# Four engine orders of a software-pipelined perceiver block replaced by four others

## What was changed

```diff
--- before.py
+++ after.py
@@ -110,21 +110,21 @@
 
 
 ORDERS = {
-    "tensor": "z:2 ga2:3 s0:1 dn0:3 ga3:3 s1:1 up2:3 dn1:3 up3:3 kv:0 ga4:3 tra:0 dn2:3 up4:3 qc:0 dec:2 kt:0 ga5:3 "
-              "up5:3 xh:2 pt00:1 gr:2 pt01:1 dn3:3 pt10:1 scan:2 pt11:1 dn4:3 pv0:1 yT:2 pv1:1 dn5:3 so:2 w_pe:1 "
-              "q0:0 ao:1 trm:2 q1:0 q2:0 lg:2 ga0:2 trb:1 q3:0 bc:1 up0:2 xp:1 ga1:2 up1:2 wr:2",
-    "scalar": "a_q1:4 a_q2:4 a_xT1:5 a_pbc:5 a_q3:4 a_gt0:6 a_pxp:5 a_ge:6 a_t0:5 a_dte:5 a_t1:5 a_gt1:6 a_wr:6 "
-              "a_t2:5 a_gt2:6 a_t3:5 a_zth:5 a_e00:4 a_t4:5 a_gt3:6 a_e01:4 a_gt4:6 a_klat:3 a_xT0:3 a_e10:4 "
-              "a_e11:4 a_qc:3 a_cth:5 a_kT:3 a_gt5:6 a_dec:5 a_xh:5 a_p00:4 a_p01:4 a_p10:4 a_p11:4 a_yT:5 a_o0:4 "
-              "a_o1:4 a_sq:5 w_act:4 a_q0:3 a_xT2:5",
-    "gpsimd": "p_w4:7 p_xd:6 p_xs:6 p_w5:7 p_r3:6 p_r4:6 p_r2:5 p_r1:3 p_keep:6 p_w0:6 p_w1:6 p_w2:6 p_mk:3 p_din:5 "
-              "p_n0:4 p_n1:4 p_w3:6",
-    "vector": "w_dve:5 d_l3a:6 d_q0:4 d_l3b:6 d_x1:5 d_l2a:5 d_qa0:4 d_l2b:5 d_q1:4 d_q2:4 d_qa1:4 d_l1a:3 d_lgc:6 "
-              "d_lg0:6 d_gs0:6 d_qa2:4 d_dt0:5 d_gp0:6 d_lg1:6 d_q3:4 d_gs1:6 d_c10:5 d_qa3:4 d_l1b:3 d_c20:5 "
-              "d_c11:5 d_c30:5 d_c21:5 d_gs2:6 d_c31:5 d_mk0:4 d_c12:5 d_mx0:4 d_gp1:6 d_c13:5 d_dt1:5 d_gp2:6 "
-              "d_mk1:4 d_dt2:5 d_gs3:6 d_mx1:4 d_c22:5 d_gp3:6 d_c23:5 d_rc0:4 d_zs:5 d_c32:5 d_rot:3 d_gs4:6 "
-              "d_c14:5 d_c33:5 d_gp4:6 d_c24:5 d_c34:5 d_rc1:4 d_silu:5 d_gm:5 d_sw:5 d_gs5:6 d_gp5:6 d_y1:5 d_y2:5 "
-              "d_out:6 d_x2:5",
+    "tensor": "q1:1 lg:3 ga0:3 q2:1 up0:3 trb:2 q3:1 ga1:3 bc:2 wr:3 xp:2 up1:3 dn0:3 ga2:3 s0:1 up2:3 ga3:3 s1:1 "
+              "z:2 up3:3 dn1:3 kv:0 tra:0 ga4:3 dn2:3 up4:3 qc:0 dn3:3 kt:0 dec:2 ga5:3 up5:3 gr:2 pt00:1 xh:2 "
+              "pt01:1 dn4:3 pt10:1 scan:2 pt11:1 pv0:1 dn5:3 yT:2 pv1:1 so:2 w_pe:1 q0:0 ao:1 trm:2",
+    "scalar": "a_sq:6 a_o1:5 w_act:5 a_q0:4 a_xT2:6 a_q1:4 a_gt0:6 a_q2:4 a_ge:6 a_xT1:5 a_q3:4 a_pbc:5 a_wr:6 "
+              "a_gt1:6 a_pxp:5 a_t0:5 a_t1:5 a_t2:5 a_dte:5 a_gt2:6 a_t3:5 a_gt3:6 a_e00:4 a_e01:4 a_t4:5 a_zth:5 "
+              "a_klat:3 a_xT0:3 a_e10:4 a_e11:4 a_gt4:6 a_cth:5 a_qc:3 a_dec:5 a_gt5:6 a_kT:3 a_xh:5 a_p00:4 "
+              "a_p01:4 a_p10:4 a_p11:4 a_o0:4 a_yT:5",
+    "gpsimd": "p_xd:5 p_xs:5 p_w5:6 p_r3:5 p_r4:5 p_r2:4 p_r1:2 p_mk:3 p_w0:5 p_w1:5 p_w2:5 p_w3:5 p_keep:5 p_n0:3 "
+              "p_din:4 p_n1:3 p_w4:5",
+    "vector": "d_lgc:6 d_qa1:4 d_lg0:6 d_gs0:6 d_l1a:3 d_lg1:6 d_q2:4 d_gp0:6 d_q3:4 d_qa2:4 d_gs1:6 d_c10:5 "
+              "d_qa3:4 d_c11:5 d_c20:5 d_l1b:3 d_dt0:5 d_c21:5 d_gp1:6 d_c30:5 d_gs2:6 d_c31:5 d_c12:5 d_mk0:4 "
+              "d_mx0:4 d_gp2:6 d_dt1:5 d_mk1:4 d_c22:5 d_c13:5 d_gs3:6 d_mx1:4 d_rc0:4 d_gp3:6 d_c32:5 d_c23:5 "
+              "d_c14:5 d_c24:5 d_c33:5 d_rot:3 d_dt2:5 d_c34:5 d_gs4:6 d_gp4:6 d_rc1:4 d_silu:5 d_zs:5 d_gs5:6 "
+              "d_gm:5 d_sw:5 d_gp5:6 d_y1:5 d_y2:5 d_x2:5 d_l3a:5 d_out:6 w_dve:4 d_q0:3 d_l3b:5 d_x1:4 d_l2a:4 "
+              "d_qa0:3 d_q1:3 d_l2b:4",
 }
```

## What the kernel has to compute

```python
x = x + xattn(layernorm(x), ctx_2048, itok, ...)   # latent attention: 16 heads, mask of 9 keys, context per batch row
x = x + mamba2(layernorm(x), ...)                  # W_in, 4-tap conv, silu, scan over 64 steps, gate, rms, W_out
x = x + moe(layernorm(x), wg, w1, v1, w2)          # 32 experts of width 96, top 8, silu(g) * u
# x: (32, 64, 256) f32; ctx_2048: (32, 1601, 256) f32

# mamba2, the part that matters here
xBC = silu(conv_b + sum(xp[:, k:k+T, :] * conv_w[:, k] for k in range(4)))
xh, Bm, Cm = split(xBC)                            # 512, 64 and 64 channels
y = scan(dt, A, Bm, xh, Cm) + D * xh
y = y * silu(z)
y = y * rsqrt(mean(y * y) + 1e-5) * norm_w
```

## Baseline

| | before |
|---|---|
| median of 3 runs | 1074.29 us |
| the profiled execution's own time | 1074.58 us |
| its span in the trace | 1072.8 us |
| mean granted TensorE clock | 0.983 |
| PE (TensorE matmul) busy | 992.9 us, 93% |
| PEld (TensorE weight load) busy | 868.8 us, 81% |
| DVE (VectorE) busy | 770.2 us, 72% |
| ACT (ScalarE) busy | 383.5 us, 36% |
| POOL (GpSimd) busy | 354.7 us, 33% |
| chain that ended last, by engine | PE 63%, DVE 23%, issue 5%, DMA 3%, POOL 2%, ACT 2% |

### Its profile

One profiled execution on the slowest core, in us unless ns is written; L12 is line 12 of the kernel. 1 busy time (PEld: TensorE's weight loads), 2 busy tenths in 40 slices (PEclk: granted clock), 3 DMA queues, 4 the chain that ended last, 5 costly groups with the idle time before them and its releaser, 6 DMA issues.

```text
span 1072.8 us, 19565 instructions
## 1 busy us (share of the span) xinstructions
PE 992.9 (93%) x7286; PEld 868.8 (81%) x7286; DVE 770.2 (72%) x1639; ACT 383.5 (36%) x1138; POOL 354.7 (33%) x373
## 2 busy tenths in 40 slices
PE   6475899999999999999999999999999999999989
PEld 5453697988889797888979788898979788897878
DVE  3548496977869596886959698695958788694732
ACT  1134234433424344343433434343334434342210
POOL 1023234151423415151342415142341515223222
PEclk9987899999999999999999999999999999999989
DMA  9430000000000000000000000000000000000000
GB/s 353 178 120 20 21 2 3 26 1 27 1 27 1 8 20 2 26 2 26 2 27 1 2 26 2 26 2 27 2 1 26 1 27 1 12 2 7 1 6 6
DMA packets 13346, 28.65 MB, mean 27 GB/s; under 512 B 3425, under 2 KB 9761, under 8 KB 12577
## 3 DMA queue, kind: packets, MB, share of 16 engines
q1 hardware_dynamic: 13216, 26.94, 7.3%
HBM read 24.84 MB, written 2.10 MB: 25 GB/s over the span
## 4 chain that ended last, share of the span: by engine, by line
PE 63%; DVE 23%; issue 5%; DMA 3%; POOL 2%; ACT 2%; SPq 1%; DVEq 0%; ACTq 0%; POOLq 0%
PE ps_y L778 11%; PE ps_g L756 9%; PE ps_u L767 9%; PE ps L620 5%; PE ps L655 5%; DVE conv L1298 5%; PE ps L637 3%; PE ps L645 3%; DMA x_in<-xt 3%; PE ps L596 3%; PE ps L730 3%; DVE conv_th L1308 3%; PE ps L679 2%; PE ps L686 2%; DVE q_rotary L1201 2%
## 5 line engine op out<-in xcount | busy, mean ns | idle before, releaser
L1062 POOL TENSOR_TENSOR hT<-gu,e_wT 128x512 f32<-128x512 f32 x96 | 132.1, 1381 | 274.6 <-DVE gu L1378 170.4
L756 PE MATMUL ps_g<-xnT,w_sb 128*128 128x128 f32 x1536 | 191.4, 278 | 0.2 <-DVE gu L1370 0.2
L756 PEld LDWEIGHTS ps_g<-xnT,w_sb 128*128 128x128 f32 x1536 | 182.1, 193 | 11.3 <-issue 10.2
L767 PE MATMUL ps_u<-xnT,v_sb 128*128 128x128 f32 x1536 | 187.7, 275 | 0.0
L767 PEld LDWEIGHTS ps_u<-xnT,v_sb 128*128 128x128 f32 x1536 | 182.2, 192 | 2.0 <-issue 0.4
L778 PE MATMUL ps_y<-w_sb,hT 128*128 128x256 f32 x768 | 183.0, 382 | 0.0
L778 PEld LDWEIGHTS ps_y<-w_sb,hT 128*128 128x128 f32 x768 | 138.5, 190 | 26.7 <-issue 11.5
L1201 DVE TENSOR_TENSOR q_rotary<-ps,c_sb 32x512 f32<-32x512 f32 (+1 forms) x192 | 133.1, 693 | 25.5 <-ACT qT L869 20.0
L878 ACT ACTIVATE probs<-probs,neg_max 128x128 f32<-128x128 f32 x256 | 99.0, 394 | 64.5 <-DVE neg_max L1230 64.5
L975 ACT ACTIVATE g_th<-ps_g 128x512 f32<-128x512 f32 x96 | 56.8, 591 | 171.4 <-PE ps_g L756 168.0
L1298 DVE SCALAR_TENSOR_TENSOR conv<-xpad,p_sb,conv 128x128 f32<-128x128 f32 x240 | 108.5, 475 | 0.7
(11 more groups left out here) (150 smaller groups left out, 1446.0 us busy)
## 6 DMA issues: line engine op xcount, KB each, us to landing
w_sb<-w SPq DMA_DIRECT2D x2, 3072.0 KB, 17.6
ctx_sb<-ctxT SPq DMA_DIRECT2D x16, 256.0 KB, 3.0
v_sb<-v SPq DMA_DIRECT2D x1, 3072.0 KB, 18.2
x_in<-xt SPq DMA_DIRECT2D x16, 128.0 KB, 3.2
x_res<-xt SPq DMA_DIRECT2D x16, 128.0 KB, 2.9
w_sb<-w_o SPq DMA_DIRECT2D x1, 2048.0 KB, 9.1
out<-x SPq DMA_DIRECT2D x16, 128.0 KB, 2.8
win_sb<-w_in SPq DMA_DIRECT2D x1, 1160.0 KB, 11.4
```

What stands on the lines that cost most here:

```text
L756: ins = mm(ps_g[:, j * P:(j + 1) * P], w1_sb[:, c, g * GW + j * P:g * GW + (j + 1) * P], xnT[:, 2, c, :], start=(c == 0), stop=(c == DC - 1))
L767: ins = mm(ps_u[:, j * P:(j + 1) * P], v1_sb[:, c, g * GW + j * P:g * GW + (j + 1) * P], xnT[:, 2, c, :], start=(c == 0), stop=(c == DC - 1))
L1062: gp.tensor_tensor(hT[:, g % 2, :, :], gu[:, g % 2, :].rearrange("p (c n) -> p c n", c=GC), e_wT[:, t % 2, :].unsqueeze(1).to_broadcast([P ...
```

## Expected

TensorE was taken to bound the steady part, busy 52.28 of 54 us. Saving 1.6 us per tile in about 14 tiles, 22 us, less 2 to 3 us for new waits, gave 20 us: 1054 us, range 1045 to 1070.

## On the chip

The edit saved 1.4% of the run time.

| | before | after |
|---|---|---|
| median, us | 1073.89 (4 runs, 1073.46 to 1075.01) | 1058.99 (4 runs, 1056.62 to 1059.58) |
| ratio, with 95% interval | | 0.9858 (0.9844 to 0.9871) |
| span of the profiled execution, us | 1072.8 | 1057.3 |
| mean granted TensorE clock | 0.983 | 0.989 |
| PE / DVE / ACT / POOL busy, us | 993 / 770 / 384 / 355 | 983 / 753 / 387 / 350 |

The account below looks back on a forecast made before the run.

Parts of the forecast that it names:

- Nearly all idle time is named: Steady part: nearly all of TensorE's 3% idle time has known waits; removing 1.6 us per tile in about 14 tiles gains 22 us.
- the conv wait: At the transposes of the convolved x, TensorE waits about 1.37 us per tile for VectorE's last conv gating; expected gone.
- both query waits: At the query products TensorE waits 0.25 us for the rotation, expected covered, and 0.17 us for x1, expected to stay.
- 3.7 us of slack: Before the gated conv, TensorE gains 1.88 us of work from z and VectorE loses 1.8 us, where 1.4 is missing.
- Logits and a gate group between two query products cover the 0.25 us: Between q1 and q2, the logits and a gate group now give TensorE work during its 0.25 us wait for the rotation.
- The 0.17 us for x1 stays: At the query products, TensorE's 0.17 us wait for x1 was expected to remain after the change.
- No new wait above some tenths of a microsecond: Walking the new lists with known durations found only small new waits, allowed 2 to 3 us in all.
- Begin and end unchanged within 5 us: The kernel's ends, bound by loads, clock rise and one tile's chain of dependences, were taken as unchanged within 5 us.

## Review

### Why the prediction was right, and where its steps failed

Forecast were 1054 us, range 1045 to 1070; measured were 1059.0 us, 14.9 us less than before. The main cause of the gain is the one named: once per tile TensorE stood idle 1.37 us for VectorE's gating of the conv, and it no longer does. With three moves on VectorE and one swap on TensorE alone the kernel took 1060.7 us and 0.49 us of that wait was left; with two down groups of TensorE and one product of GpSimd moved as well it took 1053.9 us and the wait was gone. The main reason that the whole change stays 5 us above that is a branch, below.

- "Nearly all idle time is named, 1.62 us per tile, worth 22 us": confirmed, and a little small. Where the change runs undisturbed, a turn takes 59.48 us instead of 61.49 us, 2.0 us less. With the conv wait gone and both query waits (0.25 and 0.17 us) still there, as in the run of 1053.9 us, a late turn took 59.94 us: the conv wait was worth 1.55 us, 0.18 us more than its 1.37 us of idle time, which no run explains, and the other 0.46 us goes with the two query waits.
- "The conv wait gains 3.7 us of slack, 1.9 from z on TensorE and 1.8 from a tap, an expert product and the gating of z on VectorE, where 1.4 is missing": held in the change. TensorE came for the gated conv 1.2 us before it was ready, and now comes 2.40 us after, 3.6 us more. That the sum is met so closely is in part luck: conv taps became 76 ns longer each, and a wait of VectorE of 0.69 us for ScalarE's tanh of the conv went, and the sum had neither.
- The idea behind that sum, that any work between the scores and the conv counts as slack, does not hold in general. With z put later alone, but still ahead of the third up product, the conv wait stayed at 1.36 us: VectorE waits for that product on its way, now 1.98 us instead of 0.26 us. The third gate group lost the cover of z and waited 1.5 us, and the kernel took 1100.1 us. With z one place further, behind that product, the conv wait fell to 0.55 us (1088.6 us in all, since the gate group's wait stayed). With the tap and the product moved ahead of the mask, in the kernel of 1060.7 us, VectorE waited 1.24 us longer for the third up product. What counts is work behind the last up product that VectorE really waits for: there the gating of z left VectorE's list, and a down group of 1.73 us entered TensorE's. The whole change has z behind the third up product too, and its VectorE waits for no up product between 300 and 900 us (2.6 us before), so in it the sum comes true.
- "Logits and a gate group between two query products cover the 0.25 us": the wait for the rotation is gone from the trace. "The 0.17 us for x1 stays": half right, it shows in the first turns and not in the late ones.
- "No new wait above some tenths of a microsecond; 2 to 3 us in all": this step failed. I walked through results of engines and not through the instruction queue. The change moved a down group from ahead of the scan output to ahead of the transposes, so that the scan output waits for its input until just before it starts, and the queue reaches the conditional branch behind it (around a path for wide key ranges that is never entered) later, at its third pass at 183.5 us where it was 180.1. The branch takes 3.3 to 3.8 us in each of its first six passes. It had been hidden there and now left TensorE idle 1.67, 1.25, 1.24, 1.61, 1.12 and 0.76 us ahead of or within the first query product, at passes three to eight, 7.7 us in all. With that down group put back the kernel took 1051.7 us, with the branch left out 1045.3 us. Against an undisturbed turn of 59.48 us, the first seven turns together take 9.2 us too much; with the branch left out, 0.2 us.
- "Begin and end unchanged within 5 us": held. By the starts of the once-per-tile transposes of the expert weights the begin is 0.1 us earlier and the end 2.3 us longer; the trace has 1.6 us of waits of the last down group for GpSimd's weighted product and 0.7 us of the scan output for its copied input there, neither present before.

A turn of 59.48 us where the mean of thirteen was 61.55 us, 2.07 us less, makes 26.9 us in thirteen; 9.2 us of it went to the branch and 2.2 us to the ends, which leaves the measured 15.5 us of the spans. That the forecast came within 5 us is luck in part, because two errors offset: the gain of the turns was put about 5 us too low, and the branch was not seen.

### What to carry to other kernels

In a pipeline of engines with fixed orders, find the places where one engine really waits for the other, and count slack only from the last such place to the wait in question; work further ahead delays both sides alike, and taking it from where it covered something can cost more than it gives. Before moving a step, ask also what it hides in the instruction queue: a wait just ahead of a branch uncovers the branch. A check by durations of instructions alone does not see that, and putting one step back gave half as much again as the whole change had (7.3 beside 14.9 us).

### What the runs showed of the hardware

- One conditional branch in TensorE's queue took 3.27 to 3.84 us in each of its first six passes and 0.31 to 0.42 us in the ten after them, in both kernels. Between 183 and 188 us of the kernel after a DMA queue for instructions (q8) moved two packets, 0.9 and 4.4 us behind the start of that branch; over the whole kernel such a packet has 1.31 MB / 80 = 16 KB. The Trainium skill, page "Runtime: NRT & Kernel Launch", section "Instruction fetch mechanics", says that a taken branch whose target is outside the pages already loaded makes the sequencer fetch the target's page by DMA, in blocks of 16 KiB, before it goes on. The trace agrees with the size and with a fetch while the branch stands open. In the kernel after, each of the six long passes has two such packets, the first 0.9 to 1.5 us behind the branch's start and the second about 0.6 us behind its end; each of the ten short passes has one, 0.9 to 1.6 us behind the start. With the branch left out, the kernel moved 59 such packets instead of 80. In nine of the ten short passes the one packet comes 0.5 to 0.8 us behind the branch's end, as the second of a long pass does, so what the short passes lack is the packet within the branch. Why it is absent from the seventh pass on was not tried.
- At the seventh pass the branch itself took 0.32 us, but TensorE stopped 1.12 us after three of the eight query products' matmuls, and at the eighth, 0.76 us after six (timeline of TensorE, kernel after, seventh pass):

```profile
430.10 0.50 PE L596 MATMUL ps<-qcT,wq_sb 96*128 96x128 f32 x3
431.72 0.82 PE L596 MATMUL ps<-qcT,wq_sb 96*128 96x128 f32 x5 [1.12 <-issue]
```

  A stop that wanders from three to six matmuls from one pass to the next fits no semaphore, and the profile names none. It vanished with the branch, and with the down group put back. The two stops end 3.7 and 3.6 us behind the start of their branch (428.0 to 431.72, 488.9 to 492.54), as late as the long branches end, and each has a packet 1.0 us behind that start. That TensorE stands there for the page behind the branch's target fits all of this, but is argued and not shown.
